# Six graph convolutions on one core: the root products of the last three move into the edge stage, and their tables run one batch behind

**Profiler page.** The page is one execution under the profiler, slowest core; times in us unless marked ns, Lnnn a source line. Parts: engine busy times, 40 slices in busy tenths (PEclk is TensorE's granted clock), DMA queues, the critical chain, the costliest instruction groups (busy, mean ns, idle before and its releaser), DMA issues. The chain is left out here.

```text
span 13607.5 us, 113519 instructions
## 1 busy us (share of the span) xinstructions
PE 4979.0 (37%) x28365; PEld 4353.7 (32%) x28365; DVE 3540.6 (26%) x4329; ACT 1585.4 (12%) x3647; POOL 9720.2 (71%) x9976
## 2 busy tenths in 40 slices
PE   2222223211112211111811111275555567555555
PEld 1111112111112111111411111265555566555554
DVE  3332223111112211111511111243333332333334
ACT  0000001100001000000400000150000024000001
POOL 7777777777777777777277777647777764777776
PEclk5555555555555555555755555587878778777776
DMA  3222222222222222222422222387777767777775
GB/s 80 60 60 60 60 60 53 64 64 65 65 65 60 61 65 65 64 65 64 164 64 65 65 64 65 86 288 212 216 214 212 213 214 272 211 215 213 214 213 134
DMA packets 1033857, 1639.01 MB, mean 120 GB/s; under 512 B 274097, under 2 KB 736595, under 8 KB 1033715
## 3 DMA queue, kind: packets, MB, share of 16 engines
q0 software_dynamic: 418944, 941.80, 29.1%
q1 hardware_dynamic: 611553, 692.60, 15.2%
q10 hardware_dynamic: 3218, 3.20, 0.1%
HBM read 1106.06 MB, written 530.65 MB: 120 GB/s over the span
## 5 line engine op out<-in xcount | busy, mean ns | idle before, releaser
L443 POOL DMA_INDIRECT arena<-knot_table,idx_now x3126 | 3057.5, 978 | 1179.8 <-issue 1092.9
L1152 DVE TENSOR_TENSOR_SCAN scanned<-keep,scanned,PS 128x512 f32<-128x512 bf16 x1170 | 1493.3, 1276 | 6623.0 <-PE PS L819 6582.8
L819 PE MATMUL PS<-ident,plain_rows 128*128 128x128 f32 x3136 | 851.6, 427 | 6432.6 <-DMA plain_rows<-in_x_dram,idx_now 1615.0
L825 PE MATMUL PS<-ident,arena 128*128 128x128 f32 x12544 | 2121.7, 348 | 1809.4 <-DVE arena L1135 1809.4
L819 PEld LDWEIGHTS PS<-ident,plain_rows 128*128 128x128 f32 x3136 | 560.3, 217 | 6722.6 <-issue 6722.5
L825 PEld LDWEIGHTS PS<-ident,arena 128*128 128x128 f32 x12544 | 2058.4, 261 | 1872.8 <-issue 1872.7
L443 POOL DMA_INDIRECT plain_rows<-in_x_dram,idx_now x1563 | 1635.2, 1046 | 526.3 <-issue 445.2
L443 POOL DMA_INDIRECT plain_rows<-rel_table,idx_now x1563 | 1477.5, 945 | 686.8 <-issue 649.0
L443 POOL DMA_INDIRECT plain_rows<-h_table,idx_now x1563 | 1494.0, 956 | 512.9 <-issue 460.5
L443 POOL DMA_INDIRECT plain_rows<-x_table,idx_now x1563 | 1476.3, 945 | 517.1 <-issue 456.6
L1135 DVE TENSOR_TENSOR arena<-arena,basis 128x512 f32<-128x512 f32 x1568 | 994.9, 695 | 2669.1 <-DMA arena<-knot_table,idx_now 2669.1
(11 more groups left out here) (139 smaller groups left out, 2165.7 us busy)
## 6 DMA issues: line engine op xcount, KB each, us to landing
scanned_rows<-turned_rows SPq DMA_DIRECT2D x1176, 256.0 KB
knot_table<-arena SPq DMA_DIRECT2D x196, 800.0 KB, 3.6
keep<-keep_sum SPq DMA_DIRECT2D x1568, 64.0 KB, 2.7
rel_table<-arena SPq DMA_DIRECT2D x98, 512.0 KB, 3.6
keep<-keep_max SPq DMA_DIRECT2D x784, 64.0 KB, 4.8
arena<-knot_table,idx_now POOLq DMA_INDIRECT x3126
plain_rows<-in_x_dram,idx_now POOLq DMA_INDIRECT x1563
plain_rows<-h_table,idx_now POOLq DMA_INDIRECT x1563
```

Source lines behind the costliest of these rows:

```text
L443: pool.indirect_dma_start(into[:, t * width:(t + 1) * width], None, tables[c], bass.IndirectOffsetOnAxis(ap=idx_now[:, k, h, j:j + 1].bitc ...
L819: last = nc.tensor.transpose(turn_ps[k][:, j * P:(j + 1) * P], v[:, j, :], ident[:, :])
L825: last = nc.tensor.matmul(turn_ps[k][:, j * P:(j + 1) * P], v[:, j, s, :], ident[:, :], start=(s == 0), stop=(s == CORNERS - 1))
L1152: V.tensor_tensor_scan(scanned[:, k, :], keep[:, k, :], turn_ps[k], init, *ops).then_inc(s_scanned[k], 1)
```

**Starting point.**

| what | before |
| --- | --- |
| median of 3 runs | 13634.05 us (13619.8 to 13635.74) |
| profiled execution, its own time | 13609.23 us |
| its span | 13607.5 us |
| GpSimd busy | 9720.2 us, 71% |
| TensorE busy, weight loads | 4979.0 us, 37%; 4353.7 us, 32% |
| VectorE busy | 3540.6 us, 26% |
| ScalarE busy | 1585.4 us, 12% |
| mean granted TensorE clock | 0.611 |

**Reference program.**

```python
def graph_conv(x, W_rel, b_rel, W_root):                    # convolutions 0 and 1
    agg = segment_sum(x[src], dst, 12500)                    # 200000 edges, sorted by dst
    return agg @ W_rel.T + b_rel + x @ W_root.T
# convolution 2: h = relu((x + segment_sum(x[src], dst)) @ W1 + b1) @ W2 + b2; batch norm, gamma, beta, relu
def rel_conv(x):                                             # convolution 3
    table = einsum('ni,rio->rno', x, weight)                 # 16 relations
    return segment_sum(table[etype, src], dst, 12500) + h_bias + x @ loop_weight
def spline_conv(x, W, root, bias):                           # convolutions 4 and 5
    table = einsum('ni,kio->nko', x, W)                      # 25 knots
    msg = sum over 4 corners of basis[:, None] * table[src, knot]
    agg = segment_max(msg, dst, 12500)                       # 0 for a node without edges
    return agg + x @ root + bias
x = layernorm(x + graph_conv(relu(graph_conv(x, ...)), ...))
x = layernorm(x + conv_2(x))
x = layernorm(x + rel_conv(x))
x = layernorm(x + spline_conv(relu(spline_conv(x, W1, root1, bias1)), W2, root2, bias2))
```

**Patch.** In convolutions 3, 4 and 5 the root product leaves the node stage. In step i of the edge stage (98 steps, 98 node tiles) ScalarE copies node tile i, TensorE transposes it and multiplies it by the root weights with the bias as a 65th row, and VectorE adds the product into the node values (convolutions 3 and 5: X) or copies it to H (4). The node stage then has no turning and no product: the fixed aggregate stays in a VectorE buffer, the folded array is added, and norm or relu follows in the same step. Without the stacked product, turning for the table takes batch b in the same step in which the tiles of batch b-1 are made.

```diff
@@ -68,10 +68,11 @@
...
 RUN_OF = [1, 1, 1, 1, RUN, RUN]
+FOLDED = (3, 4, 5)
 
...
 LN_STEPS = 7
-POST_STEPS = [2, 2 + LN_STEPS, 1, 2 + LN_STEPS, 2, 2 + LN_STEPS]
+POST_STEPS = [2, 2 + LN_STEPS, 1, 1 + LN_STEPS, 2, 1 + LN_STEPS]
 BN_STEPS = 4 + LN_STEPS
@@ -220,8 +223,8 @@
...
 
-        zt_ps_of = [[zt_ps[0], zt_ps[0]] if c in ALONG + (2,) else zt_ps for c in range(CONVS)]
-        y_ps_of = [[PS[:, 7, 0:BW]] * 2 if c in ALONG else y_ps for c in range(CONVS)]
+        zt_ps_of = [[zt_ps[0], zt_ps[0]] if c == 2 else zt_ps for c in range(CONVS)]
+        root_t_ps, root_ps = PS[0:D, 6, 0:P], PS[:, 7, 0:D]
         u_ps, v_ps = PS[0:D, 6:8, 0:BW], PS[0:D, 2:4, 0:BW]
@@ -321,6 +330,7 @@
...
         NODE_OF = [X, H, X, X, X, H]
+        FOLD_OF = {3: X, 4: H, 5: X}
         RES_OF = [H, X, H, X, H, X]
@@ -370,15 +380,12 @@
...
 
-            for i in range(1):
-                for k in range(2):
-                    body(i, k)
-            with eng.Fori(1, BP - 1) as i:
-                for k in range(2):
-                    body(i, k)
-            for i in range(BP - 1, BP + 1):
-                for k in range(2):
-                    body(i, k)
+            pairs(eng, body, 3, BP)
+            body(BP, 0)
+
+        def root_use(c, i):
+
+            return (c - FOLDED[0]) * NT + i
 
@@ -506,8 +513,10 @@
...
             for c, name in ((3, "L2_gnn_loop_weight"), (4, "L3_gnn_root1"), (5, "L3_gnn_root2")):
-                sp.dma_start(w_pair[c][D:P, :], a[name]).then_inc(s_weights, 16)
-            for c in range(CONVS):
+                sp.dma_start(w_pair[c][0:D, :], a[name]).then_inc(s_weights, 16)
+                sp.dma_start(w_pair[c][D:D + 1, :], a[bias_in[c]].rearrange("(r c) -> r c", r=1)
+                             ).then_inc(s_weights, 16)
+            for c in range(FOLDED[0]):
                 sp.dma_start(bias[c][:, :], a[bias_in[c]].rearrange("(r c) -> r c", r=1)
@@ -652,10 +661,35 @@
...
                         take_back(*before(i, k))
+                    if c in FOLDED and k == 0:
+                        take_root_turned(i)
+                    if c in FOLDED and k == 1 and not (isinstance(i, int) and i == GP - 1):
+                        stage_root(i + 1)
+
+                def stage_root(i):
+
+                    n = root_use(c, i)
+                    wait_for(act, s_root_t, n)
+                    act.nop(nofuse=True)
+                    nc.scalar.copy(root_in, NODE_OF[c][:, bass.ds(i * D, D)]).then_inc(s_root_in, 1)
+
+                def take_root_turned(i):
+
+                    n = root_use(c, i)
+                    act.wait_ge(s_root_t, n + 1)
+                    wait_for(act, s_root_mm, n)
+                    act.nop(nofuse=True)
+                    nc.scalar.copy(root_t[0:D, :], root_t_ps).then_inc(s_root_tc, 1)
 
...
                         stage_rows(c, 0, k)
+                if c in FOLDED:
+                    if c == 3:
+                        act.wait_ge(s_x2, BATCHES)
+                    for k in range(2):
+                        act.wait_ge(s_post[k], BP * c)
+                    stage_root(0)
                 pairs(act, edge_step, c, GP, SETUP_PAIRS if c == 1 else 0)
@@ -717,13 +751,18 @@
...
                 def node_step(i, k):
-                    if c != 2:
+                    if c in FOLDED:
+                        pass
+                    elif c != 2:
                         node_part(i, k)
...
                         stage_ends(i + 1, k)
-                    if c != 2:
+                    if c in FOLDED:
+                        act.wait_ge(s_var, norm_count(NORMED[c], i, k) + 1)
+                        deviation()
+                    elif c != 2:
                         take_z(i, k)
@@ -731,30 +770,23 @@
...
                             take_z(*after(i, k))
-                    if c in NORMED and not (isinstance(i, int) and (i, k) == (0, 0)):
+                    if c in NORMED and c not in FOLDED and not (isinstance(i, int) and (i, k) == (0, 0)):
                         act.wait_ge(s_var, norm_count(NORMED[c], *before(i, k)) + 1)
...
 
+                    j, l = before(i, k)
                     for t in range(BT):
-                        if is_batch(i - 1):
-                            take_tile(i - 1, k, t)
-                        if t == 0:
-                            j, l = after(i, k)
-                            if is_batch(j):
-                                node_part(j, l)
-                            if is_batch(i + 1):
-                                stage_ends(i + 1, k)
-                        if t == 1 and is_batch(i):
-                            take_z(i, k)
-                        if t == BT - 2:
-                            if c in NORMED and is_batch(i):
-                                act.wait_ge(s_var, norm_count(NORMED[c], i, k) + 1)
-                                deviation()
-                            j, l = before(i, k)
-                            if is_batch(j):
-                                take_x(j, l)
+                        if is_batch(j):
+                            take_tile(j, l, t)
+                        if t == 0 and is_batch(i + 1):
+                            stage_ends(i + 1, k)
+                        if t == 1 and c in NORMED and is_batch(i):
+                            act.wait_ge(s_var, norm_count(NORMED[c], i, k) + 1)
+                            deviation()
+                        if t == BT - 2 and is_batch(i):
+                            take_x(i, k)
 
@@ -762,14 +794,13 @@
...
                 if c in ALONG:
-                    node_part(0, 0)
                     steps_along(act, along_step)
...
                     pairs(act, node_step, c, BP)
-                    if c in NORMED:
+                    if c in NORMED and c not in FOLDED:
                         act.wait_ge(s_var, norm_count(NORMED[c], BP - 1, 1) + 1)
@@ -845,7 +876,29 @@
...
 
+                def turn_root(i):
+
+                    n = root_use(c, i)
+                    pe.wait_ge(s_root_in, n + 1)
+                    wait_for(pe, s_root_tc, n)
+                    pe.nop(nofuse=True)
+                    nc.tensor.transpose(root_t_ps, root_in, ident[:, :]).then_inc(s_root_t, 1)
+
+                def multiply_root(i):
+
+                    n = root_use(c, i)
+                    pe.wait_ge(s_root_tc, n + 1)
+                    wait_for(pe, s_root, n)
+                    pe.nop(nofuse=True)
+                    nc.tensor.matmul(root_ps, root_t, w_pair[c][0:D + 1, :], start=True, stop=True
+                                     ).then_inc(s_root_mm, 1)
+
+                if c == FOLDED[0]:
+                    pe.wait_ge(s_ones_row, 1)
+
                 def edge_step(i, k):
+                    if c in FOLDED:
+                        (turn_root, multiply_root)[k](i)
                     turn(i, k)
@@ -917,11 +970,7 @@
...
                     pe.wait_ge(s_ztc[k], m + 1)
-                    if c not in ALONG:
-                        wait_for(pe, s_post[k], m)
-                    elif not (isinstance(i, int) and (i, k) == (0, 0)):
-                        j, l = before(i, k)
-                        pe.wait_ge(s_post[l], node_use(c, j) + 1)
+                    wait_for(pe, s_post[k], m)
                     pe.nop(nofuse=True)
@@ -951,21 +1000,16 @@
...
 
+                    j, l = before(i, k)
                     for t in range(BT):
-                        if is_batch(i - 1):
-                            table_tile(i - 1, k, t)
-                        if t == 1 and is_batch(i):
-                            turn_z(i, k)
-                        if t == 3 and is_batch(i):
-                            multiply(i, k)
-                        if t == BT - 2:
-                            j, l = before(i, k)
-                            if is_batch(j):
-                                turn_x(j, l)
+                        if is_batch(j):
+                            table_tile(j, l, t)
+                        if t == BT - 2 and is_batch(i):
+                            turn_x(i, k)
 
...
                     steps_along(pe, along_step)
-                else:
+                elif c not in FOLDED:
                     if c == 2:
@@ -1152,7 +1194,20 @@
...
 
+                def fold_root(i):
+
+                    n = root_use(c, i)
+                    dve.wait_ge(s_root_mm, n + 1)
+                    dve.nop(nofuse=True)
+                    into = FOLD_OF[c][:, bass.ds(i * D, D)]
+                    if c == 4:
+                        V.tensor_copy(into, root_ps).then_inc(s_root, 1)
+                    else:
+                        V.tensor_tensor(into, root_ps, into, ALU.add).then_inc(s_root, 1)
+
                 def edge_step(i, k):
+                    if c in FOLDED and k == 0 and not (isinstance(i, int) and i == 0):
+                        fold_root(i - 1)
                     if c == 0:
@@ -1166,6 +1221,9 @@
...
                 scan(GP - 1, 1)
+                if c in FOLDED:
```

(51 more changed lines are left out.)

**Predicted.** It took GpSimd's gathers to bound the edge stages, and mainly PE the tables, with copies and DMA close behind. Starts 14 + 10, tables 20 + 20 and end 6 sum to 70 us less: 13565 us, between 13530 and 13607.

**Effect.** Change in run time: -0.59%.

| | before | after |
| --- | --- | --- |
| median of 4 runs each | 13634.45 us (13619.8 to 13635.74) | 13550.58 us (13547.06 to 13554.6) |
| ratio, 95% interval | | 0.9941 [0.9924, 0.9958] |
| span of the profiled execution | 13607.5 us | 13545.3 us |
| its own time | 13609.23 us | 13547.06 us |

The change takes 84 us off by the medians. It was forecast at 13565 us, between 13530 and 13607.

What follows compares the result with a forecast made beforehand.

Steps and rivals of the forecast that it cites:

- The root work hides behind the gathers: Edge stages taking on root work: GpSimd's gathers, one every 1.25 us, set their pace, so nothing is counted for it.
- The first table product starts 14 and 10 us earlier: Start of node stages 3 and 4: the product needs only batch 0, so it comes 14 and 10 us earlier.
- Each table gets 20 us shorter: Table stores in convolutions 3 and 4, 242 us each: 1.5 us less a batch, 20 us a stage.
- the strongest way to a slower kernel: Tables: stores already bind, the 40 us do not come, waits add 56 us; 13660 us, slower by over 0.2% at 0.03.
- waits between ScalarE and VectorE over the deviation: Tables, part of the slower case: waits joining ACT and DVE stall each of 28 batches by 2 us, 56 us.
- The last convolution ends 6 us sooner: End of convolution 5: fix, fold and norm alone end near 13598.8 instead of 13604.8, 6 us less.
- the two table terms: Table stores of convolutions 3 and 4: 20 us less each, the 40 us within the forecast sum of 70.

**Why the prediction was right, and which term was too small.**

**The main cause of the outcome.** The kernel went from 13634.45 to 13550.58 us mainly because TensorE set the pace of the two tables that are made along the node stages of convolutions 3 and 4, and the change took 2.27 us of turning and product off it in each batch of 7 node tiles. Traced batches went from 17.87 to 15.60 us. With that TensorE work alone put back into the changed kernel, from constants and with no waits, a batch took 17.87 us again, the stores of a table 245 us instead of 215, and the kernel 13603.8 us. With ScalarE's two old copies alone put back it took 13555.7 us and the stores 221 us. So it was TensorE's time that set the pace, not ScalarE's; had ScalarE's copies stayed, 5 to 6 of the 27 us won in each table would have been lost to them. The granted clock was 1.00 in these windows before, after and with the work put back. By the traces the three node stages lost 86 us: the stores gave 26.9 + 27.6, the earlier first store in the two stages 14.6 + 11.3, and the last stage 5.6.

**The root work hides behind the gathers: right, as far as the scatter lets one see.** The root work is the copy, transpose, product and fold of one node tile per step, now in the edge stages of convolutions 3, 4 and 5. The prediction counted nothing for it. With it taken out altogether the kernel stood at 0.9941 of the kernel before, the same ratio as with it, though each of the two ratios is known to 23 us only. The edge stage of convolution 3 is the sharpest measure: 1991.6 us with the work, 1995.8 without, 1991.3 before. Those of 4 and 5 took 2070.4 and 2063.6 us with it and 2064.9 and 2070.0 without. GpSimd fills such a stage by itself: in the kernel after, of the 1950 us from 9100 to 11050 it spent 1461.8 in gathers and 483.5 between them waiting for nothing in the profile. The spans of the traces before and after differ by only 62 us where the node stages differ by 86; the 24 us between them are of the size of the scatter, since two kernels with the same code up to the node stage of convolution 3 reached it at 8769.8 and 8791.0 us.

**The first table product starts 14 and 10 us earlier: right.** It was 14.8 and 10.9 us. The prediction added the steps that remain for batch 0. What it did not separate is where the time had gone. In convolution 3, 8.7 us were won ahead of the norm: VectorE had added batch 0's product only after it had fixed batch 1, whose aggregates came 0.6 us after that product was done. So the two parts of the change needed each other: by the times in that trace, an estimate that no run checks, the new order with the product kept would have started the norm at most 2.6 us earlier, and the product left out with the old order not at all. Another 4.6 us were the wait of the copy of batch 0's turned values behind ScalarE's deviation for batch 1. With the table two batches behind again and the deviation back ahead of that copy, but the root work still folded in, the first store came 4.1 and 1.5 us later, and the stages were 3.9 and 6.9 us longer, of some 40 won in each.

**Each table gets 20 us shorter: right in kind, the term too small.** It was 27 us. The forecast put the gain at 34 us, 13 batches of 2.6, if TensorE alone bound, and then took off two fifths, since ScalarE at 82% and DMA at a share of 0.86 might bind first. Both parts of that were off, in opposite directions. The price of the work was summed from row durations, 0.93 + 1.67 = 2.6 us, and these overlap; start to start it is 2.27. It also fell only on 12 of the 14 batches while the table was being stored, because the table ran two batches behind: 12 x 2.27 = 27.2 us, which is what the stores lost. With the work put back it lay beside 13 batches, and the stores took 29.8 and 30.7 us more, where 13 x 2.27 is 29.5. And nothing of it was given back: ScalarE came to 87%, DMA to a share of 0.95, and TensorE still has its single 0.39 us gap a batch. ScalarE's own batch was also priced from row durations, 12.8 + 1.65 = 14.45 us, and measured 13.6.

**Could the stores have bound the table?** This was the strongest way to a slower kernel. They didn't: 98 tiles of 819,200 bytes in 215.5 us are 372.5 GB/s, at a landing time of 4.6 us instead of 3.6, and TensorE was 98% busy beside them. The Trainium skill, in "DMA: Bandwidth & Descriptors", section "Where 436 GB/s comes from", says that the HBM side, about 358 GB/s as a core's half of 716, binds transfers between HBM and SBUF; by that rule the table could not have gone below an estimated 80.28 MB / 358 GB/s = 224 us, and 9 us of the gain would have been lost. The trace, at 372.5 GB/s with one core at work, does not agree; it lies below the 425 GB/s that the section "Bandwidth" of the same page gives for a 16 MB load by a single core. The prediction also feared waits between ScalarE and VectorE over the deviation. They did appear, 57.7 us of VectorE's time between 8850 and 9000 us, but VectorE had that time to spare: before, it had waited 62.9 us there for the root product.

**The last convolution ends 6 us sooner: right.** From the arrival of the last aggregates to the end of the span it went from 16.4 to 9.5 us, and the whole node stage from 148.2 to 142.6.

**The sum.** 14 + 20 + 10 + 20 + 6 = 70 us were forecast. The node stages lost 41.4 + 39.2 + 5.6 = 86 us, and the medians 84. The 14 us between forecast and median are, to within 2 us, the two table terms, 54.5 instead of 40.

**What to carry to other kernels.**

Price the work that leaves a saturated engine by the starts of its neighbours in the timeline, not by its own duration, and count it only for the rounds in which it lay beside the bounding stream. A discount for the next limit needs that limit's own time per round: here ScalarE was busy 0.816 x 17.87 = 14.6 us a batch, 1.5 of it copies that went too, so an estimated 13.1 us (13.6 measured) stood against TensorE's new 15.6. When a first result comes late, look also at what the engines' program order puts ahead of it. Work that moves into a stage paced by another engine can be free; a run without it tells only down to the scatter of that stage, which over six kernels was 5 us in one stage and 13 and 16 us in the two others.

**What the hardware showed.**

- A stream of 128x320 bf16 products ran at (8922.64 - 8918.57) / 30 = 0.136 us each at full granted clock, in the run with TensorE's work put back. The Trainium skill, in "TensorE: Matmul & The Clock Gate", section "Back-to-back issue gap", has N / 2.4 + 2.5 ns for an isolated product at 2.4 GHz, an estimated 135.8 ns for 320 columns, and says that it over-counts for a stream of products with many columns. The trace agrees with the formula's figure, but it is that of a stream: at 320 columns nothing was saved against the isolated product.
- A 64-column float32 product of this kernel, two records, cost 1.51 / 7 = 0.216 us, more than a 320-column bf16 one, and a 128-column float32 transpose 0.77 / 7 = 0.11 us.
- The stores of 800 KB went at 372.5 GB/s from one core over 215 us, with the DMA share at 0.95 in the windows inside it.
- The mean granted clock of a whole execution was 0.611 before, 0.696 after and 0.606 in the run without root work, with 0.50, 0.99 and 0.50 in the first 2400 us. The time did not follow it: of the four executions of the kernel after, the one with a mean clock of 0.616 took 13550.85 us, and the three at 0.691 to 0.698 took 13547.06 to 13554.6.
